# Attention stage: three PSUM slots of two banks shared in rotation, row maxima over two banks, and the two gathers of a unit side by side

## What was changed

The six banks of scores become three tensors of two banks, `pair_ps`, used in rotation: in a unit at place i one slot holds the two lots of natural scores, one after the other, and the other two hold the two pairs of transposed scores. The natural scores of a lot fill two banks, and one reduction takes both. The turned maxima go into rows 96 to 98 of slot 0. The two gathers of a unit stand side by side in TensorE's order. GpSimd masks the first pair of heads and VectorE the second. The value projections of two key chunks fill one use of `misc`. ScalarE's part of `take_max` stands one unit later in its order.

```diff
-        st_ps = ctx.enter_context(nc.psum_tensor(f"st_ps_{tag}", [P, 4, 512], F32))
-        nat_ps = ctx.enter_context(nc.psum_tensor(f"nat_ps_{tag}", [P, 2, 512], F32))
+        pair_ps = [ctx.enter_context(nc.psum_tensor(f"pair_ps{i}_{tag}", [P, 2, 512], F32)) for i in range(3)]
...
-        max_ps = nat_ps[KROWS:STACK, :, :]...
+        max_ps = pair_ps[0][KROWS:STACK, :, :]...
+        def place(u):
+            return (u - (CH - 1)) % CH
+        def nat_slot(u):
+            return pair_ps[(1 + place(u)) % 3]
+        def st_slot(u, pair):
+            return pair_ps[(2 + place(u) + pair) % 3]
...
# GpSimd, mask_pair
-                pool.wait_ge(exp_done, (b * UNITS + u + 1) * 2)
+                pool.wait_ge(exp_done, (b * UNITS + u) * 2 + 1)
...
-                    masked[:, u % 2, 2:4, :], probs[:, u % 2, 2:4, :],
+                    masked[:, u % 2, 0:2, :], probs[:, u % 2, 0:2, :],
...
# ScalarE, step
+                    if u == 3:
+                        take_max(b, p, 1)
+                    if u == 7 and not last:
+                        take_max(b + 1, 1 - p, 0)
...
                     exp_next(0)
+                    exp_next(1)
...
-                    if u == 2:
-                        take_max(b, p, 1)
-                    if u == 6 and not last:
-                        take_max(b + 1, 1 - p, 0)
-                    exp_next(1)
...
# VectorE
-            def take_nat(n, g, k):
-                for j in range(2):
-                    c = 2 * (k % 2) + j
-                    dve.wait_ge(nat_done, 2 * (nat_count(n, g) + k) + j + 1)
-                    nc.vector.tensor_reduce(row_max[:, g, k // 2, c:c + 1], nat_ps[:, j, :], AX_X, ALU.max).then_inc(nat_used, 1)
+            def take_nat(n, g, k, slot):
+                dve.wait_ge(nat_done, nat_count(n, g) + k + 1)
+                c = 2 * (k % 2)
+                nc.vector.tensor_reduce(row_max[:, g, k // 2, c:c + 2], slot[:], AX_X, ALU.max).then_inc(nat_used, 1)
...
+                    if not general:
+                        mask_unit(b, p, u, 1, 0, first)
+                    for k in nats[0:1]:
+                        take_nat(n, g, k, slot)
+                    if u == 3:
+                        take_max(b, p, 1)
+                    if u == 7 and not last:
+                        take_max(b + 1, 1 - p, 0)
+                    if not last:
+                        if u == 0:
+                            take_v(b + 1, 1 - p, 0, first)
+                        if u == 1:
+                            take_v(b + 1, 1 - p, 2 if general else 1, first)
+                    for k in nats[1:2]:
+                        take_nat(n, g, k, slot)
...
# TensorE, turn_max and step
+                    pe.wait_ge(exp_done, (n * HG + g) * CH * 2)
...
                         gather(pb, pp, pu, -1)
+                        for r in range(R):
+                            gather(pb, pp, pu, r)
...
+                    if nats:
+                        if i:
+                            pe.wait_ge(exp_done, exps + 1)
+                        pe.wait_ge(nat_used, nat_count(n, g) + nats[0])
+                        natural(n, np_, g, nats[0], nat_slot(u))
                     if u == 3:
                         turn_max(b, 1)
                     if u == 7 and not last:
                         turn_max(b + 1, 0)
...
                     misc_a(b, u, first, last, b2)
...
+                    if more:
+                        pe.wait_ge(exp_done, exps + (2 if i else 1))
+                        scores(sb, sp_, su, 0)
+                        if nats:
+                            pe.wait_ge(nat_used, nat_count(n, g) + nats[0])
+                        scores(sb, sp_, su, 1)
+                    if nats:
+                        pe.wait_ge(nat_used, nat_count(n, g) + nats[1])
+                        natural(n, np_, g, nats[1], nat_slot(u))
                     misc_b(b, u, first, last, b2)
```

More of the change, by code:

```diff
@@ L75, in attention @@
     T = 1 + R
+    VS = 512 // (NV * D)
+    VT = CH // VS
     Wq, bq, Wk, bk, Wv, bv, Wo = weights
@@ L117, in bank @@
             return ctx.enter_context(nc.psum_tensor(f"{name}_{tag}", [P, 512], F32))
-        st_ps = ctx.enter_context(nc.psum_tensor(f"st_ps_{tag}", [P, 4, 512], F32))
-        nat_ps = ctx.enter_context(nc.psum_tensor(f"nat_ps_{tag}", [P, 2, 512], F32))
+        pair_ps = [ctx.enter_context(nc.psum_tensor(f"pair_ps{i}_{tag}", [P, 2, 512], F32)) for i in range(3)]
         out_ps = bank("out_ps")
         misc = bank("misc")
-        max_ps = nat_ps[KROWS:STACK, :, :].rearrange("p a n -> p (a n)").bitcast(BF16).rearrange("p (h n) -> p h n", h=HPG)
+        max_ps = pair_ps[0][KROWS:STACK, :, :].rearrange("p a n -> p (a n)").bitcast(BF16).rearrange("p (h n) -> p h n", h=HPG)
         miscb = misc[:].bitcast(BF16)
@@ L388, in exp_pair @@
                     act.wait_ge(gathered, (b * UNITS + u - 1) * R)
-                nc.scalar.activation(probs[:, u % 2, 2 * pair:2 * pair + 2, :], st_ps[:, 2 * pair:2 * pair + 2, :],
+                nc.scalar.activation(probs[:, u % 2, 2 * pair:2 * pair + 2, :], st_slot((u - 1) % UNITS, pair)[:],
                                      ACT.Exp, scale=SCALE).then_inc(exp_done, 1)
@@ L468, in _, with take_v @@
             dve.wait_ge(v_fill, 6 if general else 4)
-            def take_v(n, p, c, first=False):
-                dve.wait_ge(v_done, n * CH + c + 1)
-                if c == 0 and not first:
+            def take_v(n, p, s, first=False):
+                dve.wait_ge(v_done, n * VT + s + 1)
+                if s == 0 and not first:
                     dve.wait_ge(gathered, (n - 1) * UNITS * R)
                 t0 = 1 if general else 0
-                nc.vector.tensor_tensor(v_stat[p][:, c, t0:T, :, 0:DH],
-                                        misc[:, 0:NV * D].rearrange("p (t h d) -> p t h d", t=NV, d=DH),
-                                        bv_rows[:].rearrange("p t (h d) -> p t h d", d=DH), ALU.add).then_inc(v_ready, 1)
-            def take_nat(n, g, k):
-                for j in range(2):
-                    c = 2 * (k % 2) + j
-                    dve.wait_ge(nat_done, 2 * (nat_count(n, g) + k) + j + 1)
-                    nc.vector.tensor_reduce(row_max[:, g, k // 2, c:c + 1], nat_ps[:, j, :], AX_X, ALU.max).then_inc(nat_used, 1)
+                for j in range(VS):
+                    last = nc.vector.tensor_tensor(
+                        v_stat[p][:, s * VS + j, t0:T, :, 0:DH],
+                        misc[:, j * NV * D:(j + 1) * NV * D].rearrange("p (t h d) -> p t h d", t=NV, d=DH),
+                        bv_rows[:].rearrange("p t (h d) -> p t h d", d=DH), ALU.add)
+                last.then_inc(v_ready, 1)
+            def take_nat(n, g, k, slot):
+                dve.wait_ge(nat_done, nat_count(n, g) + k + 1)
+                c = 2 * (k % 2)
+                nc.vector.tensor_reduce(row_max[:, g, k // 2, c:c + 2], slot[:], AX_X, ALU.max).then_inc(nat_used, 1)
             def split_max(n, g):
@@ L489, in split_max @@
                 i = (n * HG + g) * 3
-                dve.wait_ge(nat_used, 2 * (nat_count(n, g) + NPG))
+                dve.wait_ge(nat_used, nat_count(n, g) + NPG)
                 dve.wait_ge(max_turned, n * HG + g)
@@ L509, in mask_unit @@
                 i = (b * UNITS + u) * R + r
-                if pair == 0 and not (first and u * R + r < 2):
+                if not (first and u * R + r < 2):
                     dve.wait_ge(gathered, i - 1)
@@ L535, in note_adj @@
                                         ALU.max).then_inc(dist_used, 1)
-            for c in range(CH):
-                take_v(0, 0, c, True)
+            for s in range(VT):
+                take_v(0, 0, s, True)
             for p in range(2):
@@ L541, in _ @@
             for k in range(NPG):
-                take_nat(0, 0, k)
+                take_nat(0, 0, k, pair_ps[k % 3])
             split_max(0, 0)
@@ L545, in _ @@
             for k in range(2):
-                take_nat(0, 1, k)
+                take_nat(0, 1, k, nat_slot(UNITS - 1))
             if not general:
                 note_adj(0)
[L550 to L564, removed]
-            def step(b, p, first=False, last=False, b2=True, b3=True):
-                def maxima(u):
+            def step(b, p, first=False, last=False, b2=True, b3=True):
+                for u in range(UNITS):
+                    n, _, g, nats = nats_in(u, b, last)
+                    slot = nat_slot(u)
+                    if not last:
+                        if general and u == 1:
+                            take_v(b + 1, 1 - p, 1, first)
+                        if general and u == 3:
+                            take_v(b + 1, 1 - p, 3, first)
+                    if u == 2 and not first:
+                        normalise(b - 1, 1)
+                    if u == 6:
+                        normalise(b, 0)
+                    if not general:
[6 more added lines that the diff above has]
```

(107 more changed lines are left out.)

## What the kernel has to compute

```python
q = (src @ Wq + bq).reshape(Bb, Nn, h, dh).transpose(0, 2, 1, 3)      # h = 8, dh = 16
k = (src @ Wk + bk).reshape(Bb, Nn, h, dh).transpose(0, 2, 1, 3)
scores = jnp.einsum('bhid,bhjd->bhij', q, k) / np.sqrt(dh)
attn = jax.nn.softmax(scores, axis=-1)
out = jnp.zeros_like(q)
for r in range(Wv.shape[0]):
    v_r = (src @ Wv[r] + bv[r]).reshape(Bb, Nn, h, dh).transpose(0, 2, 1, 3)
    mask = (adj_matrix == r)[:, None]
    out = out + jnp.einsum('bhij,bhjd->bhid', attn * mask, v_r)
attn_out = out.transpose(0, 2, 1, 3).reshape(Bb, Nn, Dm) @ Wo + bo
...
```

## The kernel as it stood

| what | value |
|---|---|
| median of 3 runs | 1347.16 us (1345.42 to 1351.56) |
| profiled execution, own time | 1354.29 us |
| its span in the profile | 1352.5 us |
| busy: PE, VectorE (DVE), ScalarE (ACT), GpSimd (POOL) | 88%, 73%, 56%, 52% of the span |
| mean granted TensorE clock | 0.964 of full speed |

### Its profile

One profiled execution on the slowest core, in us unless ns is written; L12 is line 12 of the kernel. 1 busy time (PEld: TensorE's weight loads), 2 busy tenths in 40 slices (PEclk: granted clock), 3 DMA queues, 4 the chain that ended last, 5 costly groups with the idle time before them and its releaser, 6 DMA issues. The chain is left out here.

```text
span 1352.5 us, 23502 instructions
## 1 busy us (share of the span) xinstructions
PE 1191.9 (88%) x7244; PEld 600.9 (44%) x7244; DVE 983.0 (73%) x2170; ACT 758.1 (56%) x1129; POOL 696.7 (52%) x464
## 2 busy tenths in 40 slices
PE   5599999999999999999999856999659999999995
PEld 2123233333323332333233314777536677677674
DVE  2588888888988888888888824555247777878762
ACT  2356675666666666656675524555246657557551
POOL 4257666676676676667766335555102233333342
PEclk9999999999999999999999977999879999999998
DMA  4815536534752555265435013222132232222210
GB/s 108 147 40 101 97 89 112 85 93 86 132 86 83 96 103 96 88 109 91 99 76 85 17 35 95 93 79 71 52 114 96 81 94 86 92 93 75 81 47 24
DMA packets 88186, 115.82 MB, mean 86 GB/s; under 512 B 9664, under 2 KB 61248, under 8 KB 88128
## 3 DMA queue, kind: packets, MB, share of 16 engines
q1 hardware_dynamic: 88128, 115.12, 38.0%
HBM read 81.54 MB, written 33.55 MB: 85 GB/s over the span
## 5 line engine op out<-in xcount | busy, mean ns | idle before, releaser
L295 POOL TENSOR_TENSOR masked_f<-probs_f,maskT_f 128x1024 f32<-128x1024 f32 x128 | 309.2, 2420 | 221.9 <-ACT probs_f L389 190.9
L484 DVE TENSOR_REDUCE row_max_f<-nat_ps_f 128x1 f32<-128x512 f32 x512 | 325.5, 681 | 70.5 <-PE nat_ps_f L675 68.8
L389 ACT ACTIVATE probs_f<-st_ps_f 128x1024 f32<-128x1024 f32 x256 | 251.3, 1023 | 91.4 <-PE st_ps_f L688 90.2
L515 DVE TENSOR_TENSOR masked_f<-probs_f,maskT_f 128x1024 f32<-128x1024 f32 x128 | 232.8, 1819 | 5.6 <-issue 3.3
L675 PE MATMUL nat_ps_f<-k_stack_f,q_stack_f 96*128 96x512 bf16 x512 | 174.1, 399 | 56.0 <-DVE row_max_f L484 34.7
L675 PEld LDWEIGHTS nat_ps_f<-k_stack_f,q_stack_f 96*128 96x128 bf16 x512 | 40.1, 98 | 243.6 <-DVE row_max_f L484 171.9
L705 PE MATMUL out_ps_f<-masked_f,v_stat_f 128*32 128x512 f32 x1024 | 142.9, 608 | 2.1 <-POOL masked_f L295 2.0
L705 PE MATMUL out_ps_f<-probs_f,v_stat_f 128*32 128x512 f32 x1024 | 139.6, 618 | 0.5
L688 PE MATMUL st_ps_f<-q_stack_f,k_stack_f 99*128 99x512 bf16 x512 | 134.4, 381 | 0.4
L277 POOL TENSOR_SCALAR adj_is_f<-adj_in_f 128x512 bf16<-128x512 int32 x64 | 124.2, 1942 | 4.9 <-DMA adj_in_f<-in_adj 4.9
L1598 DVE SCALAR_TENSOR_TENSOR g_tm<-g_a_ps,g_col,g_a 128x512 f32<-128x512 f32 x128 | 86.9, 742 | 25.4 <-ACT g_col L1424 17.2
(11 more groups left out here) (140 smaller groups left out, 1940.1 us busy)
## 6 DMA issues: line engine op xcount, KB each, us to landing
adj_in_f<-in_adj SPq DMA_DIRECT2D x16, 1024.0 KB, 5.6
g_neg<-neg SPq DMA_DIRECT2D x32, 512.0 KB, 3.4
part<-qk_part_f SPq DMA_DIRECT2D x16, 768.0 KB, 3.3
q_stack_f<-part SPq DMA_DIRECT2D x96, 128.0 KB, 6.4
k_stack_f<-part SPq DMA_DIRECT2D x96, 128.0 KB, 7.1
neg<-neg_out_f SPq DMA_DIRECT2D x16, 512.0 KB, 10.8
x_in_f<-in_x SPq DMA_DIRECT2D x16, 256.0 KB, 2.9
attn<-attn_sb_f SPq DMA_DIRECT2D x16, 256.0 KB, 2.1
```

What stands on the lines that cost most here:

```text
L295: nc.gpsimd.tensor_tensor(masked[:, u % 2, 2:4, :], probs[:, u % 2, 2:4, :], maskT[p][:, 0, u % CH, :].rearrange("p (a n) -> p a n", a=1). ...
L389: nc.scalar.activation(probs[:, u % 2, 2 * pair:2 * pair + 2, :], st_ps[:, 2 * pair:2 * pair + 2, :], ACT.Exp, scale=SCALE).then_inc(exp_d ...
L484: nc.vector.tensor_reduce(row_max[:, g, k // 2, c:c + 1], nat_ps[:, j, :], AX_X, ALU.max).then_inc(nat_used, 1)
L515: nc.vector.tensor_tensor(masked[:, slot, 2 * pair:2 * pair + 2, :], probs[:, u % 2, 2 * pair:2 * pair + 2, :], maskT[p][:, r, u % CH, :]. ...
```

## A guess before measuring

The prediction took TensorE as the fullest engine in attention, busy 186 of 200 us, VectorE next at 172. Gain 0.45 less 0.25 gave 0.2 us a unit, 25 us over 128 units: 1347 to about 1322; predicted 1323, range 1287 to 1360.

## On the chip

New time over old: 1.073, so slower.

The change made the kernel slower: 1447.82 us (median of 4 runs, 1442.08 to 1449.94) against 1347.6 us before (median of 4 runs too; the 1347.16 us ahead of the prediction were 3 of them), a ratio of 1.073 with a 95% interval of 1.069 to 1.078. That is 100 us more.

The account below looks back on a forecast made before the run.

Parts of the forecast that it names:

- The step that failed: Attention stage, TensorE: of 0.6 us a unit saved, 0.45 was counted, since the new order has waits of its own.
- the exponentials: Attention units: the second pair of exponentials now gates the next scores and VectorE's mask ahead of the reductions; no separate size.
- The gain on TensorE: Attention stage: fewer waits before natural scores and paired natural matmuls save 0.6 us a unit, of which 0.45 was counted.
- Its first part: TensorE before natural scores: waits for a reduction to free a single bank, 35.8 us of 600, 0.34 us a unit.
- The second part: TensorE: a lone natural matmul counts 0.39 us, two together 0.61, so pairing four saves up to 0.3 us a unit.
- The gain on VectorE: VectorE reductions: two of 0.68 us become one estimated at 1.2 us, saving 0.3 us a unit; the mask stays.
- The wait for the copies of the maxima: After the maxima are turned, next scores wait for ScalarE's copy: about 2 us a graph, 0.25 us a unit.
- The way to a slower kernel: Most units: VectorE waits for the second exponential; units grow 0.15 us, time near 1366; slower overall had chance 0.27.
- Its second half: Within the slower way: the second natural lot cannot start before the first is reduced; part of 0.15 us a unit.

## Looking back

### Why the prediction was wrong

The prediction was 1323 us, from 25 us of gain; the kernel took 1447.8 us, 100 us more than before. It missed by 125 us: 79 of them are a stall that it put at nothing, and 46 are the gain that did not come (or the cost of taking the stall away), since the kernel without the stall still took 1368.7 us.

The main cause of the outcome is this stall. Before TensorE can turn a group's row maxima, VectorE splits them in four small steps, 16 numbers a partition. The four took about 1.0 us in all before and about 2.9 us on average after, 4.0 us at the turn ahead of the next graph. There GpSimd works on two long instructions in a row, and the first two steps wait for one each to end. TensorE stands 3.04 us there, once a graph, and 1 us at the graph's other turn, where it stood 0.2 to 0.4 us at each before. Behind the long stand it runs at half clock, a gather taking 1.94 us instead of 1.06. With nothing changed but that GpSimd waits until the maxima are split, the kernel took 1368.7 us against 1350.1 before, and TensorE's wait for the split fell from 47.5 to 0.3 us in 600: by the ratios to the kernel before, 78 of the 100 us are this.

- The step that failed was "of these 0.6 us on TensorE I count 0.45, since the new order has waits of its own": the split was given no term. New waits were listed only for the copies and the exponentials. That the last natural lot (the last two matmuls of natural scores, which complete the maxima) moved from between two gathers to behind the next scores, right in front of the split, was in the diff and was left out. In the old kernel, that move alone raised the time from 1349.1 to 1385.7 us. The trace before already held the warning: the first split step took 454 ns on average there and its equals about 180, and one that took 0.80 us ended at 520.50 us, GpSimd's mask at 520.46.
- The gain on TensorE did not come. Its first part was that waits for reductions go away, up to 0.34 us a unit (four heads and 128 keys). That figure was misread: of the 35.8 us in 600, 8.5 were a wait for ScalarE's copy and 26.4 for reductions, so 0.25 us a unit. The wait for reductions rose to 35.9 us, 0.40 a unit, and was 0.39 with GpSimd held. One slot holds both lots of a unit, so the second waits for the first one's reduction, up to 1.8 us in unit 6. The second part, up to 0.3 us a unit from pairing natural matmuls, was 0.05: they counted 130.3 us for 399 before and 124.2 for 396 with GpSimd held, since most stood in pairs already.
- The gain on VectorE was over-sized. The paired reduction takes 1.22 us, as estimated at 1.2, but two single ones back to back took 1.27 to 1.29 us together, not twice 0.68. That is 0.10 to 0.14 us a unit instead of 0.3. VectorE's total busy time rose, from 983 to 1036 us: the split counts 2.9 instead of 1.0 us, and a maximum over a single column, once a graph, 1.26 instead of 0.15. That one too ends with a GpSimd mask, but TensorE does not wait for it.
- The wait for the copies of the maxima was right in kind and size: 26.2 us for 23 turns, 2.3 us a graph, against 2 us forecast. That the size fits is in part luck: the forecast reckoned with ScalarE's copy alone, and the last to end was VectorE's, behind a mask and a reduction, at 534.45 us, ScalarE's at 534.41. Alone this wait did not decide: with GpSimd held as well, taking most of this wait away left the time at 1370.7 us.
- The way to a slower kernel was named as VectorE waiting for the second exponential, and 1366 us. That wait was 2.7 us in 600. Its second half, the second natural lot held back by the first, did happen: 0.15 us a unit more wait for reductions, which is 19 us over 128 units, the size that it was given. It is no more than a fifth of the outcome.
- The chain that ended last on the page says nothing of this: it names the last stage. The waits by engine in the attention stage, and the mean time of instructions too small to cost anything, do.

The half clock is part of the 78 us; how large a part stays open. Filling TensorE's stand with 12 matmuls whose results nobody uses lifted the granted clock from 0.91 to about 0.95 and gave back 10 us (1437.4 us). The stand itself is 4.1 us a graph instead of 0.6, so some 56 us over 16 graphs (an estimate from 200 to 800 us). Which engine masks which pair of heads does not matter: with that swap undone alone the kernel took 1453.2 us. The gathers side by side cost some 30 us where the turn is late: put apart around the turn, 1418.6 us in one run. About 20 us of the 100 are not settled between the reductions' waits of the shared slots, the wait for the copies, the smaller parts of the change and the cost of the hold in the experiment.

What happens between VectorE and GpSimd is what the page "SBUF — State Buffer" of the Trainium skill describes under "Who interferes with whom": a VectorE instruction with two SBUF inputs, or one in a two-port mode, and a GpSimd instruction that reads SBUF exclude each other for a whole instruction, and the one that comes second blocks fully. The trace agrees for GpSimd's multiplies and subtractions: the split's subtraction with two SBUF inputs ended at 530.92 us and GpSimd at 530.88, and the reductions, which read PSUM, kept their 1.2 us under the same GpSimd work. The first step, with one SBUF input, was held too; whether it ran in a two-port mode the trace does not show. At the other turn the trace does not agree that the whole instruction is waited out: GpSimd's cast of int32 ran from 502.73 to 504.22 us, while the step with two SBUF inputs ended at 503.36 and the last step, again with two, took its usual 0.19 us at 503.61 (GpSimd's spans in a profile are rough). The same page of the Trainium skill, under "Summary: rules for kernel authors", says to schedule whichever of the two is off the critical path; the hold that gave back 78 us follows that.

For the clock, the page "TensorE: Matmul & The Clock Gate" of the Trainium skill, in "HAM oscillation — how this bites in real kernels", tells of a kernel whose TensorE falls back to the lower clock in the idle gaps between its matmuls, again and again. The trace agrees with the fall: 0.50 behind the stand of 3.04 us, with 1.00 ahead of it.

### What to carry to other kernels

When a diff moves the last piece that a short chain waits for, follow the chain to its end. Here it was a serial chain of tiny instructions on VectorE, and it cost most where it started while GpSimd had two long instructions on SBUF ahead of it. Look at the mean time of the smallest instructions: one that takes 1.2 us for 16 numbers, and 0.18 elsewhere, is waiting inside, and VectorE's idle time before it, 0.8 us for 23, does not show that. Here a single wait that puts the off-path engine behind the short chain was worth 78 us. And when a time is saved by merging two instructions, take what the two cost back to back, not twice the time of one.

### What the runs showed of the hardware that was not expected

A VectorE instruction on 128 x 16 numbers took 2.04 us instead of 0.18, and ended with a 2.12 us multiply of GpSimd. It works in both directions: in the run with GpSimd held, GpSimd's own split, started at 530.19 us just behind a VectorE mask that began at 530.11, took 3.13 us instead of 2.13. TensorE also fell to half clock after shorter stands: 2.05 us, close behind another of 0.47, in the run with the fill, and 1.82 us in the run with GpSimd held. In the changed kernel the same stand, 1.81 us, left the next two gathers at 1.06 and 1.04 us, as at full clock. In the run with the late lot alone, a stand of 2.92 us was not followed by a fall: the granted clock was 1.00 in the windows across it and behind it. So the length of one stand did not settle the clock in these runs.
